# A fused decoder layer: two banks for the second pair's first six pieces, twelve dummy products before the first turning of the maxima, and one count a step later

**Profile.** How to read it: one execution, slowest core, us unless ns; L and a number is a source line. 1 busy time by engine, 2 the same in 40 slices (tenths; PEclk the granted TensorE clock), 3 DMA queues, 4 the chain that set the end, 5 groups by cost and what they waited for, 6 DMA issues and landing times.

```text
span 434.2 us, 8377 instructions
## 1 busy us (share of the span) xinstructions
PE 399.4 (92%) x3246; PEld 335.8 (77%) x3246; DVE 228.2 (53%) x626; ACT 151.3 (35%) x315; POOL 144.0 (33%) x232
## 2 busy tenths in 40 slices
PE   8899999878999899989898889999999999999990
PEld 8798678536756676567665568999999999999990
DVE  3779775877568877787886355121322222223110
ACT  3222331325655566545565642212121121212110
POOL 4547321123325555344544625111112211111221
PEclk9999999989999999999999889999999999999997
DMA  7960163736014710173000135599987877871000
GB/s 229 348 146 0 63 171 106 245 85 188 24 48 113 215 43 25 53 218 100 26 26 29 47 115 165 178 381 390 334 269 240 282 237 237 267 261 43 11 20 8
DMA packets 53303, 64.97 MB, mean 150 GB/s; under 512 B 5244, under 2 KB 48173, under 8 KB 53264
## 3 DMA queue, kind: packets, MB, share of 16 engines
q1 hardware_dynamic: 50096, 60.09, 43.8%
q0 software_dynamic: 2304, 3.85, 2.8%
q10 hardware_dynamic: 864, 0.50, 0.4%
HBM read 43.04 MB, written 9.51 MB: 121 GB/s over the span
## 4 chain that ended last, share of the span: by engine, by line
PE 77%; DVE 13%; ACT 3%; issue 3%; DMA 2%; SPq 1%; POOL 1%; ACTq 0%; DVEq 0%; POOLq 0%
PE bank L1424 16%; PE bank L1400 16%; PE bank L1135 7%; PE bank L1221 4%; PE bank L1274 2%; PE bank L1051 2%; PE bank L1061 2%; DVE mx L818 2%; PE bank L1166 2%; PE bank L1200 2%; PE bank L1141 2%; PE bank L1154 2%; PE bank L1412 2%; PE bank L1131 2%; DVE parts L792 2%
## 5 line engine op out<-in xcount | busy, mean ns | idle before, releaser
L516 POOL DMA_INDIRECT out_dram<-region_q x32 | 29.4, 917 | 125.6 <-DVE region_q L986 120.7
L463 POOL TENSOR_SCALAR_AFFINE_SELECT pT<-pT 128x256 f32<-128x256 f32 (+1 forms) x96 | 47.0, 496 | 57.4 <-ACT pT L594 56.0
L594 ACT ACTIVATE pT<-bank 128x512 f32<-128x512 f32 x96 | 55.9, 595 | 20.1 <-PE bank L1200 10.4
L995 DVE TENSOR_SCALAR region_q<-bank 128x480 f32<-128x480 f32 x16 | 10.5, 657 | 80.3 <-PE bank L1400 80.3
L535 ACT ACTIVATE region_q<-bank 128x320 f32<-128x320 f32 (+1 forms) x40 | 18.7, 470 | 92.1 <-PE bank L1424 59.7
L818 DVE TENSOR_REDUCE mx<-bank 128x2 f32<-128x512 f32 x64 | 42.3, 682 | 2.9 <-PE bank L1166 2.7
L1424 PE MATMUL bank<-region_q,region_k 128*128 128x160 f32 x256 | 36.4, 300 | 0.0
L1400 PE MATMUL bank<-region_q,region_k 128*128 128x160 f32 x256 | 36.1, 299 | 0.0
L1400 PEld LDWEIGHTS bank<-region_q,region_k 128*128 128x128 f32 x256 | 35.2, 190 | 0.0
L661 ACT ACTIVATE region_q<-bank 128x480 f32<-128x480 f32 (+1 forms) x32 | 16.1, 504 | 54.7 <-PE bank L1400 54.7
L1424 PEld LDWEIGHTS bank<-region_q,region_k 128*128 128x128 f32 x256 | 35.0, 190 | 0.0
(11 more groups left out here) (189 smaller groups left out, 843.2 us busy)
## 6 DMA issues: line engine op xcount, KB each, us to landing
region_k<-in_L_ffn_w_dram SPq DMA_DIRECT2D x16, 1024.0 KB, 6.8
region_w<-in_L_ffn_w_dram SPq DMA_DIRECT2D x8, 1024.0 KB, 6.4
region_v<-in_L_ffn_w_dram SPq DMA_DIRECT2D x8, 1024.0 KB, 5.6
region_q<-parts SPq DMA_DIRECT2D x48, 128.0 KB, 2.4
region_k<-parts SPq DMA_DIRECT2D x48, 128.0 KB, 2.5
slots<-blank SPq DMA_DIRECT2D x1, 2600.0 KB, 14.8
region_q<-slots SPq DMA_DIRECT2D x16, 162.5 KB, 4.7
cx<-in_ctx_dram SPq DMA_DIRECT2D x4, 512.0 KB, 4.7
```

The lines of the kernel that those rows point to most:

```text
L463: pool.affine_select(out=view, in_=view, compare_op=ALU.is_ge, fill=0.0, base=0, pattern=[[0, heads], [1, P]], channel_multiplier=-1).then ...
L516: pool.indirect_dma_start(out=out_rows, out_offset=bass.IndirectOffsetOnAxis(ap=xd[:, e % XR, j, D + 3:REC].bitcast(U32), axis=0), in_=yo[ ...
L594: act.activation(pT[:, n % 6, :], bank[2 + n % 2], ACT.Exp, scale=1.0 / D ** 0.5).then_inc(exp_ok, 1)
```

**Starting point.**

| what | value |
|---|---|
| time, median of 3 | 434.85 us (434.79 to 437.12) |
| profiled execution, its own time | 436.13 us |
| its span | 434.2 us |
| PE busy | 399.4 us (92%) |
| DVE busy | 228.2 us (53%) |
| ACT busy | 151.3 us (35%) |
| chain that ended last | PE 77%, DVE 13%, ACT 3%, issue 3%, DMA 2%, SPq 1% |
| granted TensorE clock, 91 to 93 us | 0.50 |
| granted TensorE clock, 244 to 246 us | 0.50 |
| granted TensorE clock, whole span | 0.981 |

**Computes.**

```python
x = x + retention(layernorm(x))                     # 4 pairs of sequences, 256 wide, decay 0.96875
h = layernorm(x)                                    # 8 sequences of 256 tokens
q, k, v = h @ wq + bq, ctx @ wk + bk, ctx @ wv + bv # 16 heads of 16
scores = q @ k.T - causal                           # masked, then softmax(scores / 16)
x = x + softmax(scores / 16) @ v @ wo + bo
h = layernorm(x)
e = argmax(softmax(h @ gate_w.T))                   # top-1 of 16 experts, 160 slots each
x = x + prob * (relu(h @ w1[e]) @ w2[e])            # tokens beyond the slots are dropped
```

**Patch.** The pieces 1, 3 and 5 of the second pair go to bank 4, its other seven stay in bank 7, and from piece 1 to piece 5 a piece waits for the reading of the last but one instead of the last. At a turning of maxima the wait for the next piece's bank comes ahead of the wait for the maxima, and at the first turning twelve dummy products into bank 7 stand between them. The visit 5 of the sixth sequence (b = 5) goes from 14 to 15 steps on TensorE and VectorE.

```diff
         def piece_bank(p, i):
-            return bank[7] if p else bank[2 + i % 2]
+            if p == 0:
+                return bank[2 + i % 2]
+            return bank[4] if p == 1 and i in (1, 3, 5) else bank[7]
...
-                for b, v in visits_at(T, DVE_VISITS):
+                for b, v in visits_at(T, DVE_VISITS, counts=COUNTS):
...
             def project(p, i):
                 if p >= 1:
-                    pieces_read(p, i)
+                    pieces_read(p, i - 1 if p == 1 and 1 <= i <= 5 else i)
...
             def maxima_turned(b, T):
+                pieces_read(*next_piece(T))
+                if b == 0:
+                    stay_warm(WARM_FIRST)
                 pe.wait_ge(s_max, 3 * NU * (b + 1))
-
-                pieces_read(*next_piece(T))
...
-                for b, v in visits_at(T, PE_VISITS):
+                for b, v in visits_at(T, PE_VISITS, counts=COUNTS):
...
+COUNTS = [15 if b == B - 3 else 14 for b in range(B)]
...
+WARM_FIRST = 12
...
-def visits_at(T, visits, last=None):
+def visits_at(T, visits, last=None, counts=None):
 
     return [(b, v) for b in range(B) for v, late in (last if last and b >= B - 2 else visits).items()
-            if T == (b + 2) * BANKS + LEAD + late]
+            if T == (b + 2) * BANKS + LEAD + (counts[b] if counts and v == 5 else late)]
```

**After the run.** The kernel needs nearly the same time, 0.46% less.

Over 22 runs of each kernel, taken in turn, the changed kernel takes 435.21 us and the kernel before 436.85 us (medians). The means of the runs compared are 435.01 and 437.02 us. Their ratio is 0.9954, with a 95% interval of 0.9933 to 0.9974: the change gains 0.46%, or 2.0 us (the two medians lie 1.6 us apart). The profiled executions differ less: 433.8 us of span after (its own time 435.64 us) against 434.2 us before (436.13 us).

What follows compares the result with a forecast made beforehand. No engine's throughput was taken as the bound, but a chain through piece 5, its reading, the last maxima, the first turning and SyncE's queue. The sum: 434.85 - 1.7 - 0 = 433.15 us; predicted 433.1, between 431.2 and 434.8.

Steps and rivals of the forecast that it cites:

- The base of the sum: The time before the change from which the forecast subtracted its gain: 434.85 us.
- The turning moves by 1.4 to 2.0 us: First turning of the maxima, at 89.40 us before: earlier by 1.4 to 2.0 us, 1.7 as the likeliest.
- Piece 5: Second pair's piece at 84.67 us: with a second bank it need not wait for VectorE's reading of piece 4, 0.88 us.
- the early pieces: Pieces 1 to 3 lose small waits, 0.36 us at piece 1, but VectorE's maxima and statistics hold part of that back.
- The gain passes through the queue: SyncE's queue, busy from 90.71 to 108.23 us, moves whole with the turning; second pair's first scores wait for its last copy.
- The dummies cost nothing: Before the first turning: they fit in the wait of 2.44 us, cost nothing and may keep the clock.
- a faster piece 6: Behind the first turning: worth little, since TensorE then waits for the queue and had only 0.59 us to spare.
- What follows the queue is rigid: From the second pair's first scores on: what follows is rigid, so the turning's gain reaches the end.
- its way to a slower kernel: Shifted pipeline or longer gap behind the moved count lowers the clock some 3 us more: 436.3 us; slower had chance 0.05.
- The later count is worth nothing: Sixth sequence: one bank of shifted scores moves ahead, the next still waits for ScalarE until 243.22 us; gain 0.
- The half clock behind it stays: Behind the sixth sequence's later count: the clock of 0.50 stays.

**Why the path was right and the time was missed.**

The main cause of the measured gain of 2.0 us (ratio 0.9954, 0.9933 to 0.9974) is the second bank for the second pair's pieces 1, 3 and 5. It brings the first turning of the maxima forward from 89.40 to 87.11 us, and with it the start of SyncE's queue of 24 copies, which the second pair's first scores wait for. Counted from the second pair's first piece, where no edit has acted yet and the traces lie up to 0.8 us apart, the turning moved by 2.25 us with the banks alone and by 2.24 us with the full change. With the twelve dummies alone it moved by nothing, and the kernel took 1.0004 (0.9978 to 1.0029) of the time before; with the later count alone it also took 1.0004 (0.9972 to 1.0036). With the banks alone the time is less clear than the trace: 0.9974, 0.9928 to 1.002. So the banks are needed for the gain; that they would give all of it without the dummies is not shown. With six of the copies issued ahead of the turning, the scores came another 1.40 us sooner (106.63 instead of 108.03 us) and the ratio fell from 0.9954 to 0.9915 (0.9883 to 0.9947). That the queue is the cap is thus shown by taking part of it away.

Point by point:

- **The base of the sum: wrong, and this put the time outside the range.** The prediction took 434.85 us, the median of three runs, as the time before and ended at 433.1 us, between 431.2 and 434.8. Over 22 runs the kernel before has a median of 436.85 us, with times from 434.76 to 440.2; less the 1.7 us forecast, that would have been 435.15. The change was measured at 435.21 us, above the range. A range for an absolute time has to hold the scatter of the base too.
- **The turning moves by 1.4 to 2.0 us, 1.7 as the likeliest: too small.** It moved by 2.24 us. Piece 5, which the forecast gave 0.88 us, brought 1.14 of it, pieces 1 to 4 brought 1.02, and the way from piece 5 to the turning 0.08. The forecast let VectorE hold back part of what the early pieces save; it held back next to nothing.
- **That the gain of 2.0 us lies near the 1.7 forecast is in part luck.** The turning moved by 0.5 us more than forecast, and behind it the traces after the change gave back 1.6 us that the forecast did not have (below); the kernel before loses time to the clock too, in other places.
- **The gain passes through the queue: right.** SyncE's queue is busy from the turning to 105.94 us, and the second pair's first scores wait for its last copy.
- **The dummies cost nothing, and a faster piece 6 (the product right behind the turning) is worth little: right.** With the dummies alone the turning did not move, piece 6 took 1.96 us instead of 3.26, and the wait for the copies grew from 0.59 to 1.43 us. About 0.5 us of the 1.30 came through to the scores.
- **What follows the queue is rigid, so that its lead reaches the end: wrong.** After the change TensorE is done sooner ahead of the second pair's first scores and stands still for 0.70 us and then 1.64 us, instead of 0.65 and 0.59. Behind that the granted clock is 0.54 from 108 to 110 us and 0.61 from 110 to 112 us, that is 1.2 GHz for most of it, and the lead falls from 2.52 to 0.88 us: 1.64 us given back. It did so in both traces of the two banks with the twelve dummies, with the later count and without; it did not with the banks alone (wait 1.39 us), the dummies alone (1.43 us) or the later count alone (1.38 us), nor where six copies were issued earlier (no wait). The prediction named such a fall only as its way to a slower kernel. The Trainium skill (TensorE: Matmul & The Clock Gate, "What's actually happening") says that the monitor runs freely and does not reset with the kernel, so that the turning point of the clock varies; by that rule the same wait may or may not lower it. The traces agree: behind 2.44 us of waiting before the first turning the clock fell in the kernel before (0.57 from 90 to 94 us) and stayed at 1.00 with the later count alone, whose program is the same up to there.
- **The later count is worth nothing: no gain from it shows. The half clock behind it stays: wrong.** Without the count the change has the same ratio, 0.9954 (0.9928 to 0.9979), and the clock near 244 us was 1.00 after the change, with the count and without it, where it had been 0.50 before.
- **Not foreseen: the expert stage can take lead back.** In the profiled execution 1.33 us went at 305 us, where rows of the fifth expert landed at 304.42 us, 0.26 us earlier than before, while TensorE came 1.73 us earlier. Why the rows came so late in this trace is open. It is no fixed floor: with six copies issued earlier VectorE took them up at 300.05 us, and the lead stayed at 4.22 us to the end. The Trainium skill (DMA: Bandwidth & Descriptors, "Where 436 GB/s comes from") puts the limit of one core's HBM traffic near 358 GB/s, half of what a stack gives to two cores, and that of its ports at 435. This kernel runs on one core, and its trace shows 386 GB/s from 280 to 300 us with the DMA engines fully busy: above the first figure and below the second, and the measurement decides.

What stays open: the share of the dummies. Beside the banks the times were narrower with them (a standard deviation of 1.07 us over 21 runs, and 0.97 us over 12 without the later count, against 1.95 us over nine with the banks alone), but the ratios' intervals overlap and part of these runs were on different chips. Open too is why 26 dummies more ahead of the second pair's scores gave a ratio of 1.0031 (0.9994 to 1.0068), although they held the clock where they stood; the mean clock of its runs was 0.981, against 0.989 for the kernel before on the same chip. Open, too, is what tells the waits of 1.62 and 1.64 us, behind which the clock fell, from those of 1.38 to 1.43 us, behind which it did not: the traces are too few to say.

**What to carry to other kernels.**

When a chain is shortened, ask what its next link can take up: here a queue of 24 copies, whose issuing takes 16.3 us, capped a lead of 3.60 us at 2.52, and with six of them ahead the kernel took 432.36 us, against 435.29 us for the change without its later count on the same chip: a further 2.9 us. In the traces the wait that is gone was 1.6 us long and the half clock behind it cost as much again; that the two make up the 2.9 us is an estimate from them. A lead that ends in a longer wait of TensorE can be lost twice, once by waiting and once by the clock behind it. And where single times scatter by 5 us, forecast the difference, and give the absolute time a range that holds the base's scatter.

**What the runs showed of the hardware.**

The granted clock fell for 3 to 5 us at a time, and not at fixed places: with the same instructions and the same wait of 2.44 us before it, it fell in one trace and not in another, and with the later count alone its one fall was at 212 to 216 us, a place where no other trace had one. What a fall cost depended on what stood behind it. The falls at 108, at 212 and at 244 us cost 1.6, 1.6 and 1.1 us of lead. The one at 91 us made piece 6 longer by 1.30 us, and only about 0.5 us of that got past the queue of copies. The one from 257 to 262 us in the kernel before cost nothing that shows against the other traces.

In the expert stage the fifth expert's rows, a transfer of 162.5 KB among weights of 1 MB, were taken up 4.63 us earlier than before where TensorE was 4.22 us ahead, 2.48 us earlier where it was 3.00 us ahead, and only 0.26 us earlier where it was 1.73 us ahead. In the last case 1.33 us of lead was lost.
